# An aggregation-and-experts kernel on eight cores: another start-up order, chunk by chunk

## The chip, the cores and the metric

The kernel runs on the eight cores of one Trainium2 chip, with one program on all of them and no traffic between them. Cores 0 to 3 are one die, cores 4 to 7 the other. The metric is the device time in microseconds of one execution, taken from the slowest core. A core has five engines that run their own instruction streams and wait for each other through semaphores: TensorE (PE in the profile, its weight loads PEld), VectorE (DVE), ScalarE (ACT), GpSimd (POOL), and SyncE (SP), which here only issues transfers.

## The reference

`x` is 4096 x 128, `adj` a 4096 x 4096 matrix with about two nonzero entries in a thousand and a full diagonal, held dense. Everything is float32.

```python
def conv(x, a, eps, W, b):              # three layers
    ax = a @ x
    h = ax + (1.0 + eps[0]) * ax
    for i in range(3):
        h = relu(h @ W[i].T + b[i])
    return h

# x1: the layer norm of x;  x2: an input of its own;  both with the same adj
merged = concatenate((conv(layernorm(x), adj, ...), conv(x2, adj, ...)), axis=1)
x = x + merged @ Wm.T + bm

# then a mixture of experts on the layer norm of the new x
shared = three layers 128-128-128-128
gates = softmax(f @ gW + gb); top 2 of 4 experts, softmax over the two gate values
expert e = three layers 128-128-64-128
x = x + shared + sum of the two chosen experts, weighted
```

Nearly all the arithmetic is `adj @ x1` and `adj @ x2`. The branches are called 0 (the layer norm of x, `z` in the names) and 1 (x2).

## The kernel before

Each core computes 512 of the 4096 result rows. Its part of the adjacency, 512 x 4096, is laid out by the host so that it arrives as 16 **chunks** of 128 x 1024 (512 KB); a chunk holds two **nodes** of 128 columns of the matrix by 512 result rows. Two chunks make a **group** (four nodes, 512 rows of x and of x2, 256 KB each); there are eight groups, 0 to 7. Group g uses chunks 2g and 2g+1. The first four chunks (`CUT = 4`) are loaded and split as halves of 256 KB, one node each, called pieces.

The products are done in the rounded 32-bit format, with every operand split into a high and a low part: `hi = round(a)` on ScalarE, `lo = a - hi` on VectorE. A node and branch then cost three matmuls of 128x512: high by high (L783), low x by high adjacency (L786), high x by low adjacency (L789). 32 nodes, two branches and three products make 192 of them. The low part takes the home of the raw data, so a tile is loaded once and overwritten in place.

For branch 0 each group of x is normalised first: moments on VectorE (L530, L516: four `bn_stats`, a copy, four `bn_aggr`), `var`, `neg_mean`, `rstd` and `shift` on GpSimd (L337 to L354), then four activations on ScalarE (L400), one a node, then the split (`z_hi` L407 on ScalarE, `z_lo` L545 on VectorE). x2 needs the split only (L380, L540).

What sets the order is written out by hand in each engine's program. SyncE issues all loads on one queue, without waits, in the order of the calls of `load_x`, `load_x2` and `load_chunk`. ScalarE and VectorE work through their lists (from L413 and from L571) in order, so an instruction that waits holds back all behind it. TensorE begins with 13 **fillers** (L794), matmuls on a zeroed tile whose result nobody reads, then runs groups 0 and 1 branch by branch: both chunks of branch 1, then both chunks of branch 0, which wait for the group's `z_lo`. With chunk 0 there are two more fillers after each node (`BRIDGE`). From group 2 on it goes chunk by chunk: branch 1, then branch 0. The last two chunks are done for the first half of the result rows first; what is left of them is interleaved with the **tail**. The tail is the rest of the program (the three layers, the merge, the gates and the experts), in the order of four tables, one an engine, which the change leaves alone. Its first step on ScalarE is `scaled_sum` (L443), which waits for branch 0's sum of the first half.

`adj_hi` has six slots (`HI_RING`): the split of chunk c waits until TensorE has used chunk c - 6 in branch 0 (`adj_used`). The loads of the constants and weights come behind chunk 15.

## Time and profile before

| | us |
|---|---|
| median of 3 executions | 83.74 |
| lowest and highest | 83.4, 84.54 |
| the profiled execution, its own time | 83.16 |
| its span on the slowest core (core 0) | 81.4 |
| spans of the eight cores | 80.5 to 81.4 |
| busy: TensorE | 73.9 (91%) |
| busy: VectorE | 56.1 (69%) |
| busy: ScalarE | 52.5 (65%) |
| busy: GpSimd | 26.2 (32%) |
| bytes moved | 14.79 MB, mean 182 GB/s |

The span goes from the first to the last instruction of a core; the execution's own time has some 1.8 us more around it. A busy time is the union of an engine's instructions. In the 40 slices of the page, 2.03 us each, a digit is the busy share in tenths. In a group of the profile the numbers behind the bar are the busy time and the mean duration of one instruction; a duration holds the instruction's latency, so instructions that follow each other closely overlap in the records, and the distance between their starts is what one costs in a row. A load's number "to landing" counts from its issue.

### The profile page before, as it was taken

What the parts mean: (1) busy time and instruction counts of PE and PEld (TensorE: products, weight loads), DVE (VectorE), ACT (ScalarE), POOL (GpSimd) and SP (SyncE); (2) the same over time, 40 slices, a digit from 0 to 9 for tenths busy, and PEclk for the clock granted to TensorE, in tenths of its full rate; (3) what the DMA queues carried; (4) which work ended last, traced back from release to release, by engine and by line L of the source; (5) the groups of instructions that cost most, each with busy time, mean ns of one, the idle gap of its engine ahead of it and who ended that gap; (6) DMA issues with size and microseconds to landing.
All of it is one profiled execution on the core that took longest, in us unless ns stands there. A gap on an engine that the chain in (4) does not pass through costs nothing.

```text
span 81.3 us, 1203 instructions; the slowest of 8 cores (80.5 to 81.4 us)
## 1 busy us (share of the span) xinstructions
PE 73.9 (91%) x371; PEld 56.2 (69%) x371; DVE 56.1 (69%) x184; ACT 52.5 (65%) x103; POOL 26.2 (32%) x50
## 2 busy tenths in 40 slices
PE   3980997998999999999999999999999999999960
PEld 1320463885886788888888888999994685967850
DVE  1271389999888989979995979306466688866250
ACT  6034977299999989999999991042404449695400
POOL 4054005759937071280690000298004022000000
PEclk9999579999999999999999999999999999999999
DMA  1889989999999999999999895100000000000011
GB/s 23 242 149 264 305 249 389 292 249 378 297 327 308 344 295 349 290 357 334 295 318 246 258 316 210 41 0 0 13 0 0 0 0 0 0 0 12 0 65 65
DMA packets 7043, 14.79 MB, mean 182 GB/s; under 512 B 1390, under 2 KB 2044, under 8 KB 7036
## 3 DMA queue, kind: packets, MB, share of 16 engines
q1 hardware_dynamic: 7036, 14.71, 59.3%
q8 instruction: 3, 0.05, 0.2%
q14 instruction: 4, 0.03, 0.1%
HBM read 14.45 MB, written 0.26 MB: 181 GB/s over the span
## 4 chain that ended last, share of the span: by engine, by line
PE 66%; DVE 16%; DMA 7%; ACT 5%; issue 1%; POOL 1%; SPq 1%
PE banks L783 15%; PE banks L786 15%; PE banks L789 15%; DMA adj_raw<-in_adj_dram 7%; PE banks L840 5%; DVE adj_lo L499 4%; PE banks L936 4%; DVE stats L530 3%; PE banks L904 3%; PE banks L854 3%; ACT adj_hi L385 2%; ACT z_raw L400 2%; PE banks L869 2%; DVE mv L516 2%; DVE z_lo L545 1%; DVE stats L510 1%
## 5 line engine op out<-in xcount | busy, mean ns | idle before, releaser
L783 PE MATMUL banks<-adj_hi,z_hi 128*128 128x512 f32 (+1 forms) x72 | 28.4, 394 | 2.7 <-ACT adj_hi L385 2.2
L789 PE MATMUL banks<-adj_lo,z_hi 128*128 128x512 f32 (+1 forms) x72 | 26.8, 372 | 0.4 <-DVE adj_lo L499 0.4
L786 PE MATMUL banks<-adj_hi,z_lo 128*128 128x512 f32 (+1 forms) x72 | 26.9, 373 | 0.0
L783 PEld LDWEIGHTS banks<-adj_hi,z_hi 128*128 128x128 f32 x72 | 13.8, 191 | 6.9 <-issue 2.7
L505 DVE TENSOR_TENSOR adj_lo<-adj_raw,adj_hi 128x1024 fp32r<-128x1024 f32 x12 | 14.7, 1221 | 2.7 <-ACT adj_hi L393 2.7
L789 PEld LDWEIGHTS banks<-adj_lo,z_hi 128*128 128x128 f32 x72 | 13.8, 192 | 3.2 <-DVE adj_lo L499 1.0
L440 ACT ACTIVATE work<-banks,bcol 128x256 f32<-128x256 f32 x22 | 9.7, 473 | 9.1 <-PE banks L840 6.5
L786 PEld LDWEIGHTS banks<-adj_hi,z_lo 128*128 128x128 f32 x72 | 13.9, 193 | 2.1
L337 POOL TENSOR_TENSOR var<-mv,eps 128x4 f32<-128x4 f32 (+1 forms) x10 | 5.0, 500 | 29.9 <-DVE mv L516 29.9
L400 ACT ACTIVATE z_raw<-z_raw,shift,rstd 128x128 f32<-128x128 f32 x32 | 13.1, 480 | 0.0
L393 ACT ACTIVATE adj_hi<-adj_raw 128x1024 fp32r<-128x1024 f32 x12 | 12.4, 1051 | 0.5 <-DMA adj_raw<-in_adj_dram 0.4
L343 POOL TENSOR_TENSOR rstd<-var,mhalf 128x4 f32<-128x4 f32 (+1 forms) x10 | 10.3, 1033 | 0.2
L530 DVE BATCH_NORM_STATS2 stats<-z_raw 128x6 f32<-128x128 f32 x32 | 6.9, 278 | 2.4 <-DMA z_raw<-in_x_dram 2.4
L499 DVE TENSOR_TENSOR adj_lo<-adj_raw,adj_hi 128x512 fp32r<-128x512 f32 x8 | 5.3, 680 | 4.0 <-ACT adj_hi L385 4.0
L840 PE MATMUL banks<-work,w_plain 128*128 128x256 f32 x28 | 7.8, 389 | 0.2
L385 ACT ACTIVATE adj_hi<-adj_raw 128x512 fp32r<-128x512 f32 x8 | 4.9, 625 | 4.4 <-DMA adj_raw<-in_adj_dram 4.4
L794 PE MATMUL banks<-idle 128*128 128x512 bf16 x17 | 6.2, 521 | 1.2 <-DVE idle L570 1.2
L380 ACT ACTIVATE z_hi<-z_raw 128x512 fp32r<-128x512 f32 x8 | 5.0, 624 | 2.8 <-DMA z_raw<-in_x_dram 2.6
L545 DVE TENSOR_TENSOR z_lo<-z_raw,z_hi 128x512 fp32r<-128x512 f32 x8 | 5.4, 671 | 0.5 <-ACT z_hi L407 0.3
L840 PEld LDWEIGHTS banks<-work,w_plain 128*128 128x128 f32 x28 | 4.6, 190 | 1.4 <-ACT work L440 0.8
L540 DVE TENSOR_TENSOR z_lo<-z_raw,z_hi 128x512 fp32r<-128x512 f32 x8 | 5.5, 684 | 0.0
L628 DVE TENSOR_SCALAR work<-banks,bcol 128x256 f32<-128x256 f32 x6 | 2.9, 477 | 3.5 <-PE banks L840 3.5
(85 smaller groups left out, 82.8 us busy)
## 6 DMA issues: line engine op xcount, KB each, us to landing
adj_raw<-in_adj_dram SPq DMA_DIRECT2D x12, 512.0 KB, 15.8
z_raw<-in_x_dram SPq DMA_DIRECT2D x16, 256.0 KB, 10.8
...
```

The source lines that it names most:

```text
L343: nc.gpsimd.tensor_tensor(rstd[:, slot, ts], var[:, slot, ts], mhalf[:, ts], ALU.pow).then_inc(rstd_sem, 1)
L385: nc.scalar.activation(adj_hi[:, c % HI_RING, cols], adj_raw[:, c, cols], ACT.Copy).then_inc(adj_hi_ready, 1)
L393: nc.scalar.activation(adj_hi[:, c % HI_RING, :], adj_raw[:, c, :], ACT.Copy).then_inc(adj_hi_ready, 1)
L400: last = nc.scalar.activation(rows, rows, ACT.Identity, scale=rstd[:, g, t:t + 1], bias=shift[:, g, t:t + 1])
L440: return nc.scalar.activation(dst, src, ACT.Relu, bias=bcol[:, bias_col:bias_col + 1])
L499: nc.vector.tensor_tensor(adj_lo[:, c, cols], adj_raw[:, c, cols], adj_hi[:, c % HI_RING, cols].bitcast(F32), ALU.subtract).then_inc(adj_l ...
L505: nc.vector.tensor_tensor(adj_lo[:, c, :], adj_raw[:, c, :], adj_hi[:, c % HI_RING, :].bitcast(F32), ALU.subtract).then_inc(adj_lo_ready, 1)
L530: last = nc.vector.bn_stats(stats[:, g, t, :], z_raw[:, 0, T * g + t, :])
L783: nc.tensor.matmul(dst, zh, ah, start=start, stop=False)
L786: nc.tensor.matmul(dst, zl, ah, start=False, stop=False)
L789: return nc.tensor.matmul(dst, zh, al, start=False, stop=stop)
L840: return nc.tensor.matmul(dst, wtile(w_plain, k), rhs, start=start, stop=stop)
```

## The change

The diff, without the declaration of the new semaphore `ln_piece_done` and an empty line:

```diff
@@ -25,8 +25,7 @@
 LAST = 2
 CUT = 4
 BY_BRANCH = 2
-WARM_UP = 13
-BRIDGE = 2
+WARM_UP = 26
 LN_EPS = 1e-5
 WROWS = 3 * NEXP + 2
@@ -290,22 +290,20 @@
             load_x(0)
             load_x2(0)
+            load_x(1)
             load_chunk(0)
             load_chunk(1)
-            load_x(1)
+            load_piece(2, 0)
+            load_x(2)
             load_x2(1)
-            load_chunk(2)
-            load_x(2)
+            load_piece(2, 1)
             load_chunk(3)
-            load_x2(2)
-            load_x(3)
             for g in range(BY_BRANCH, XG):
                 load_chunk(CPG * g)
-                if g + 2 < XG:
-                    load_x(g + 2)
+                if g + 1 < XG:
+                    load_x(g + 1)
+                load_x2(g)
                 load_chunk(CPG * g + 1)
-                if g + 1 < XG:
-                    load_x2(g + 1)
             sp.dma_start(bbc[:], bias_bc.partition_broadcast(P)).then_inc(const_landed, 16)
             sp.dma_start(bcol[:], bias_cols).then_inc(const_landed, 16)
             sp.dma_start(brow[:], bias_rows).then_inc(const_landed, 16)
@@ -358,6 +356,7 @@
                                     bbc[:, 0:P].unsqueeze(1).to_broadcast([P, T, P]), ALU.add
                                     ).then_inc(x_bias_ready, 1)
             pool.wait_ge(weights_landed, 32)
+            pool.wait_ge(dve_setup, 3)
             nc.gpsimd.tensor_copy(first_hi[:], w_plain[:, W_FIRST * P:W_COLS]).then_inc(first_hi_ready, 1)
             pool.wait_ge(first_hi_ready, 1)
             nc.gpsimd.tensor_tensor(first_lo[:], w_plain[:, W_FIRST * P:W_COLS], first_hi[:].bitcast(F32),
@@ -401,9 +401,14 @@
                                                 bias=shift[:, g, t:t + 1])
                 last.then_inc(ln_done, 1)
+            def split_z_piece(h):
+                act.wait_ge(ln_piece_done, h + 1)
+                nc.scalar.activation(z_hi[:, 0, CW * h:CW * (h + 1), :], z_raw[:, 0, CW * h:CW * (h + 1), :], ACT.Copy
+                                     ).then_inc(z_hi_ready, 1)
+
             def split_z(g):
-                act.wait_ge(ln_done, g + 1)
+                act.wait_ge(ln_done, g)
                 nc.scalar.activation(x_rows_of(z_hi, 0, g), x_rows_of(z_raw, 0, g), ACT.Copy).then_inc(z_hi_ready, 1)
@@ -412,25 +417,23 @@
             split_x2(0)
             split_piece(0, 0)
-            normalise_x(0)
+            split_z_piece(0)
             split_piece(0, 1)
-            split_z(0)
             split_piece(1, 0)
             split_piece(1, 1)
+            split_z_piece(1)
+            split_piece(2, 0)
+            normalise_x(1)
             split_x2(1)
-            split_piece(2, 0)
             split_piece(2, 1)
             split_piece(3, 0)
+            split_z(1)
             split_piece(3, 1)
-            normalise_x(1)
-            split_z(1)
-            split_x2(2)
             for g in range(BY_BRANCH, XG):
                 split_chunk(CPG * g)
                 normalise_x(g)
+                split_x2(g)
                 split_z(g)
-                if g + 1 < XG:
-                    split_x2(g + 1)
                 split_chunk(CPG * g + 1)
             act.wait_ge(const_landed, 64)
             nc.scalar.activation(id_sel[:], cst[:, 0:C_LOWER], ACT.Copy
@@ -444,13 +447,13 @@
                                             scale=scale[:, 0:1])
             def conv_input(part, _):
-                act.wait_ge(dve_setup, 3)
+                act.wait_ge(dve_setup, 1)
                 act.wait_ge(agg_done[0][part.half], 1)
                 scaled_sum(part).then_inc(conv_in[0][part.half], 1)
             def partial(part, _):
-                act.wait_ge(dve_setup, 3)
+                act.wait_ge(dve_setup, 1)
                 act.wait_ge(agg_done[0][0], 1)
                 scaled_sum(part).then_inc(partial_ready[0], 1)
@@ -540,8 +543,23 @@
                 nc.vector.tensor_tensor(x_rows_of(z_lo, 1, g), x_rows_of(z_raw, 1, g),
                                         x_rows_of(z_hi, 1, g).bitcast(F32), ALU.subtract).then_inc(x2_lo_ready, 1)
+            def normalise_piece(h):
+
+                dve.wait_ge(rstd_ready, 1)
+                for t in range(CW * h, CW * (h + 1)):
+                    rows = z_raw[:, 0, t, :]
+                    last = nc.vector.tensor_scalar(rows, rows, mv[:, 0, t, 0:1], rstd[:, 0, t:t + 1],
+                                                   ALU.subtract, ALU.mult)
+                last.then_inc(ln_piece_done, 1)
+
+            def split_z_piece(h):
+                tiles = slice(CW * h, CW * (h + 1))
+                dve.wait_ge(z_hi_ready, h + 1)
+                nc.vector.tensor_tensor(z_lo[:, 0, tiles, :], z_raw[:, 0, tiles, :],
+                                        z_hi[:, 0, tiles, :].bitcast(F32), ALU.subtract).then_inc(z_lo_ready, 1)
+
             def split_z(g):
-                dve.wait_ge(z_hi_ready, g + 1)
+                dve.wait_ge(z_hi_ready, CPG + g)
                 nc.vector.tensor_tensor(x_rows_of(z_lo, 0, g), x_rows_of(z_raw, 0, g),
                                         x_rows_of(z_hi, 0, g).bitcast(F32), ALU.subtract).then_inc(z_lo_ready, 1)
@@ -571,33 +589,32 @@
             x_stats(0)
             x_moments(0)
             split_x2(0)
+            x_stats(1)
+            x_moments(1)
+            normalise_piece(0)
+            normalise_piece(1)
             split_piece(0, 0)
             split_piece(0, 1)
+            split_z_piece(0)
             split_piece(1, 0)
-            x_stats(1)
-            x_moments(1)
             split_piece(1, 1)
-            split_z(0)
-            split_x2(1)
-            split_piece(2, 0)
-            split_piece(2, 1)
+            split_z_piece(1)
             x_stats(2)
             x_moments(2)
+            split_piece(2, 0)
+            split_x2(1)
+            split_piece(2, 1)
             split_piece(3, 0)
+            split_z(1)
             split_piece(3, 1)
-            x_stats(3)
-            x_moments(3)
-            split_z(1)
-            split_x2(2)
             for g in range(BY_BRANCH, XG):
+                if g + 1 < XG:
+                    x_stats(g + 1)
+                    x_moments(g + 1)
                 split_chunk(CPG * g)
-                if g + 2 < XG:
-                    x_stats(g + 2)
-                    x_moments(g + 2)
+                split_x2(g)
                 split_z(g)
                 split_chunk(CPG * g + 1)
-                if g + 1 < XG:
-                    split_x2(g + 1)
             setup()
             def scaled_sum(part):
@@ -778,6 +795,8 @@
                 zh, zl = z_hi[:, v, CW * c + k, :], z_lo[:, v, CW * c + k, :]
                 ah = by_rows(adj_hi[:, c % HI_RING], k)[:, cols]
                 al = by_rows(adj_lo[:, c], k)[:, cols]
+                if v == 1 and k == 0 and c % CPG == 0:
+                    pe.wait_ge(x2_hi_ready, c // CPG + 1)
                 if c < CUT and v == 1:
                     pe.wait_ge(adj_hi_ready, ready(c, k))
                 nc.tensor.matmul(dst, zh, ah, start=start, stop=False)
@@ -795,24 +814,21 @@
             pe.wait_ge(idle_ready, 1)
             keep_warm(WARM_UP)
-            pe.wait_ge(x2_hi_ready, 1)
             everything = slice(0, ROWS)
-            for g in range(BY_BRANCH):
-                for c in range(CPG * g, CPG * (g + 1)):
-                    for k in range(CW):
-                        aggregate(agg[1], c, 1, k, everything, start=(c == 0 and k == 0), stop=False)
-                        if c == 0:
-                            keep_warm(BRIDGE)
-                pe.wait_ge(z_lo_ready, g + 1)
-                for c in range(CPG * g, CPG * (g + 1)):
-                    for k in range(CW):
-                        ins = aggregate(agg[0], c, 0, k, everything, start=(c == 0 and k == 0), stop=False)
-                    ins.then_inc(adj_used, 1)
-            for c in range(CPG * BY_BRANCH, CHUNKS - LAST):
-                pe.wait_ge(adj_lo_ready, ready(c))
+            for c in range(CPG):
+                for k in range(CW):
+                    aggregate(agg[1], c, 1, k, everything, start=(c == 0 and k == 0), stop=False)
+            for c in range(CPG):
+                pe.wait_ge(z_lo_ready, c + 1)
+                for k in range(CW):
+                    ins = aggregate(agg[0], c, 0, k, everything, start=(c == 0 and k == 0), stop=False)
+                ins.then_inc(adj_used, 1)
+            for c in range(CPG, CHUNKS - LAST):
+                if c >= CUT:
+                    pe.wait_ge(adj_lo_ready, ready(c))
                 for v in (1, 0):
                     if v == 0:
-                        pe.wait_ge(z_lo_ready, c // CPG + 1)
+                        pe.wait_ge(z_lo_ready, CPG + c // CPG)
                     for k in range(CW):
                         ins = aggregate(agg[v], c, v, k, everything, start=False, stop=False)
                 ins.then_inc(adj_used, 1)
@@ -823,7 +839,7 @@
                     if v == 1:
                         pe.wait_ge(adj_lo_ready, ready(c))
                     else:
-                        pe.wait_ge(z_lo_ready, c // CPG + 1)
+                        pe.wait_ge(z_lo_ready, CPG + c // CPG)
                     for k in range(CW):
                         ins = aggregate(agg[v][:, halves[0].cols], c, v, k, halves[0].cols, start=False,
                                         stop=(c == CHUNKS - 1 and k == CW - 1))
```

In words, engine by engine:

- **Loads.** x of group 1 comes third, ahead of the adjacency. Chunks 0 and 1 and the first half of chunk 2 follow directly. From then on x is loaded one group ahead of its adjacency instead of two, and x2 within its own group instead of one ahead, between the group's two chunks.
- **Group 0's x** is normalised by VectorE in two pieces of two nodes (`normalise_piece`), split in the same two pieces, and it waits for `rstd` where ScalarE waited for `shift`. Other groups are normalised by ScalarE as before.
- **Moments** of x are taken one group ahead of its use instead of two, and ahead of the group's adjacency on VectorE.
- **TensorE** runs 26 fillers at the start and none later, and goes chunk by chunk from chunk 2 on. Group 0 stays branch by branch, with a wait for each half of `z_lo`.
- ScalarE's first scaled sums wait for the first step of VectorE's setup instead of the third; GpSimd waits for the third before it splits the experts' weights.

How rows move on SyncE's queue, at the start of the program. `z_raw` at L274 is a group of x, at L277 a group of x2; `adj_raw` 128x512 is a piece, 128x1024 a chunk. Before:

```order
L274 DMA z_raw<-in_x_dram 128x512
L277 DMA z_raw<-in_x_dram 128x512
L280 DMA adj_raw<-in_adj_dram 128x512 x4
L274 DMA z_raw<-in_x_dram 128x512
L277 DMA z_raw<-in_x_dram 128x512
L280 DMA adj_raw<-in_adj_dram 128x512 x2
L274 DMA z_raw<-in_x_dram 128x512
L280 DMA adj_raw<-in_adj_dram 128x512 x2
L277 DMA z_raw<-in_x_dram 128x512
L274 DMA z_raw<-in_x_dram 128x512
L289 DMA adj_raw<-in_adj_dram 128x1024
```

And now:

```order
L274 DMA z_raw<-in_x_dram 128x512
L277 DMA z_raw<-in_x_dram 128x512
L274 DMA z_raw<-in_x_dram 128x512
L280 DMA adj_raw<-in_adj_dram 128x512 x5
L274 DMA z_raw<-in_x_dram 128x512
L277 DMA z_raw<-in_x_dram 128x512
L280 DMA adj_raw<-in_adj_dram 128x512 x3
L289 DMA adj_raw<-in_adj_dram 128x1024
```

Chunk 3's two pieces are the last two of the 128x512 form in both; they stand behind the same number of bytes, and the first whole chunk (chunk 4) has two transfers fewer ahead of it.

How rows move on ScalarE, from its first split to the first whole chunk (L406 and L412 are the new lines of the splits of z; L380 splits x2). Before:

```order
L380 ACTIVATE z_hi<-z_raw 128x512
L385 ACTIVATE adj_hi<-adj_raw 128x512
L400 ACTIVATE z_raw<-z_raw,shift,rstd 128x128 x4
L385 ACTIVATE adj_hi<-adj_raw 128x512
L407 ACTIVATE z_hi<-z_raw 128x512
L385 ACTIVATE adj_hi<-adj_raw 128x512 x2
L380 ACTIVATE z_hi<-z_raw 128x512
L385 ACTIVATE adj_hi<-adj_raw 128x512 x4
L400 ACTIVATE z_raw<-z_raw,shift,rstd 128x128 x4
L407 ACTIVATE z_hi<-z_raw 128x512
L380 ACTIVATE z_hi<-z_raw 128x512
L393 ACTIVATE adj_hi<-adj_raw 128x1024
```

And now:

```order
L380 ACTIVATE z_hi<-z_raw 128x512
L385 ACTIVATE adj_hi<-adj_raw 128x512
L406 ACTIVATE z_hi<-z_raw 128x256
L385 ACTIVATE adj_hi<-adj_raw 128x512 x3
L406 ACTIVATE z_hi<-z_raw 128x256
L385 ACTIVATE adj_hi<-adj_raw 128x512
L400 ACTIVATE z_raw<-z_raw,shift,rstd 128x128 x4
L380 ACTIVATE z_hi<-z_raw 128x512
L385 ACTIVATE adj_hi<-adj_raw 128x512 x2
L412 ACTIVATE z_hi<-z_raw 128x512
L385 ACTIVATE adj_hi<-adj_raw 128x512
L393 ACTIVATE adj_hi<-adj_raw 128x1024
```

Group 0's four normalisations are gone, group 1's stand three pieces of adjacency earlier, and group 1's split of z (L407, now L412) stands between the two pieces of chunk 3.

On VectorE, the stretch that ends with group 1's `z_lo` (L545, now L563). Before:

```order
L516 BN_AGGR mv<-stats 128x2 x4
L499 TENSOR_TENSOR adj_lo<-adj_raw,adj_hi 128x512 x2
L530 BN_STATS stats<-z_raw 128x6 x4
L514 COPY waiter<-stats 128x1
L516 BN_AGGR mv<-stats 128x2 x4
L545 TENSOR_TENSOR z_lo<-z_raw,z_hi 128x512
L540 TENSOR_TENSOR z_lo<-z_raw,z_hi 128x512
```

And now:

```order
L519 BN_AGGR mv<-stats 128x2 x4
L502 TENSOR_TENSOR adj_lo<-adj_raw,adj_hi 128x512
L543 TENSOR_TENSOR z_lo<-z_raw,z_hi 128x512
L502 TENSOR_TENSOR adj_lo<-adj_raw,adj_hi 128x512 x2
L563 TENSOR_TENSOR z_lo<-z_raw,z_hi 128x512
L502 TENSOR_TENSOR adj_lo<-adj_raw,adj_hi 128x512
```

No moments stand between chunk 3's low parts and group 1's `z_lo` any more, and chunk 3's second piece stands behind it.

## Rows read from the trace of the kernel before

**Rows 1.** The page: busy time by engine; DMA's busy tenths in 40 slices.
```profile
PE 73.9 (91%) x371; PEld 56.2 (69%) x371; DVE 56.1 (69%) x184; ACT 52.5 (65%) x103; POOL 26.2 (32%) x50
...
DMA  1889989999999999999999895100000000000011
```

**Rows 2.** Timeline of TensorE: start us, us, instruction, idle before it and its releaser.
```profile
19.85 0.39 PE L786 MATMUL banks<-adj_hi,z_lo 128*128 128x512 f32 x1
20.07 0.39 PE L789 MATMUL banks<-adj_lo,z_hi 128*128 128x512 f32 x1
...
20.54 0.19 PEld L783 LDWEIGHTS banks<-adj_hi,z_hi 128*128 128x128 f32 x1 [0.50 <-DVE z_lo L545]
```

**Rows 3.** Timeline of ScalarE, around 54 us.
```profile
53.94 0.84 ACT L443 ACTIVATE work<-banks,scale 128x256 f32<-128x256 f32 x2 [4.41 <-PE banks L789]
```

**Rows 4.** Spans of the cores.
```profile
core 0: 81.4 us, clock 0.979
```

**Rows 5.** Three adjacency loads of SyncE: last two numbers issue; under it landing.
```profile
L280 SPq DMA_DIRECT2D adj_raw<-in_adj_dram x1: 432/432/432, 2.1 to 2.1; - x1
...
DMA to landing us min/median/max: 6.5/6.5/6.5
...
L280 SPq DMA_DIRECT2D adj_raw<-in_adj_dram x1: 738/738/738, 6.9 to 6.9; - x1
...
DMA to landing us min/median/max: 8.7/8.7/8.7
...
L289 SPq DMA_DIRECT2D adj_raw<-in_adj_dram x1: 660/660/660, 27.9 to 27.9; - x1
...
DMA to landing us min/median/max: 16.8/16.8/16.8
```

**Rows 6.** Timelines of ScalarE, then VectorE, before that restart.
```profile
15.59 1.24 ACT L385 ACTIVATE adj_hi<-adj_raw 128x512 fp32r<-128x512 f32 x2 [1.45 <-DMA adj_raw<-in_adj_dram]
16.73 1.64 ACT L400 ACTIVATE z_raw<-z_raw,shift,rstd 128x128 f32<-128x128 f32 x4
18.40 0.63 ACT L407 ACTIVATE z_hi<-z_raw 128x512 fp32r<-128x512 f32 x1
...
19.83 0.66 DVE L545 TENSOR_TENSOR z_lo<-z_raw,z_hi 128x512 fp32r<-128x512 f32 x1
```

**Rows 7.** Groups of ScalarE (busy us, mean ns); then timeline of VectorE.
```profile
L393 ACT ACTIVATE adj_hi<-adj_raw 128x1024 fp32r<-128x1024 f32 x12 | 12.2, 1048 | 0.3 <-DMA adj_raw<-in_adj_dram 0.3
...
21.01 1.21 DVE L505 TENSOR_TENSOR adj_lo<-adj_raw,adj_hi 128x1024 fp32r<-128x1024 f32 x1
22.15 0.86 DVE L530 BATCH_NORM_STATS2 stats<-z_raw 128x6 f32<-128x128 f32 x4
...
23.40 0.66 DVE L545 TENSOR_TENSOR z_lo<-z_raw,z_hi 128x512 fp32r<-128x512 f32 x1
...
63.04 0.60 DVE L522 TENSOR_SCALAR work<-work,mv,rstd 128x128 f32<-128x128 f32 x2 [0.72 <-POOL rstd L343]
```

**Rows 8.** Timeline of GpSimd.
```profile
5.63 0.48 POOL L337 TENSOR_TENSOR var<-mv,eps 128x4 f32<-128x4 f32 x1 [4.13 <-DVE mv L516]
...
6.21 1.46 POOL L343 TENSOR_TENSOR rstd<-var,mhalf 128x4 f32<-128x4 f32 x1
7.81 0.20 POOL L354 TENSOR_TENSOR shift<-neg_mean,rstd 128x4 f32<-128x4 f32 x1
...
21.11 1.18 POOL L349 TENSOR_TENSOR neg_mean<-zero,mv 128x4 f32<-128x4 f32 x1
```

**Rows 9.** Timeline of TensorE at the start.
```profile
1.23 4.70 PE L794 MATMUL banks<-idle 128*128 128x512 bf16 x13 [1.23 <-DVE idle L570]
...
10.27 0.50 PE L783 MATMUL banks<-adj_hi,z_hi 128*128 128x512 f32 x1 [2.47 <-ACT adj_hi L385]
```

**Rows 10.** Waits on core 4, 16 to 40 us: us in total, times, longest.
```profile
PEld banks L783 <- DVE adj_lo L505: 0.7, 1, 0.7
```

**Rows 11.** Busy time in a stretch, with TensorE's granted clock, DMA share, GB/s.
```profile
11.40:15.00 3.60, 3.60 (x10) 2.47 (x10) 3.57 (x14) 2.27 (x4) 1.68 (x3) 0.53 1.01 324
```

1 line of the change is left out of this document (added).

## The prediction, made before the changed kernel ran

> **What bounds the kernel now.** I read the page first: TensorE is busy for 91% of the span, and from the sixth of the 40 slices to the 22nd the DMA line stands at nine tenths or more [rows 1]. Both are near full in the stream, so a gain has to come from the front, and DMA is the next wall. Then the timeline around the last long wait of TensorE on the slowest core: up to 20.07 us matmuls come 0.22 to 0.23 us apart; the next begins with its weight load at 20.54 us, which waited for the low part of group 1's normalised x (`z_lo`, L545) [rows 2]. From there the chain of waits holds TensorE alone up to the tail. The tail's first step on ScalarE, L443, starts at 53.94 us, 33.40 us after the restart, and the tail lasts to 81.4, 27.45 us [rows 3, 4]. The stream has no other wait of note: 36 of its 192 full-size products lie ahead of the restart and 12 in the tail, and the 144 between take 33.40/144 = 0.232 us each, the spacing of rows 2. I use 0.23. So the span is the restart, plus a stream of fixed length, plus a fixed tail.
>
> Why is the restart so late? Chunk 3's first half lands at 6.9 + 8.7 = 15.6 us [rows 5]. ScalarE splits both halves, only then normalises group 1 (16.73, 1.64 us) and splits it (18.40 to 19.03); VectorE, with the moments of groups 2 and 3 in front, reaches `z_lo` at 19.83 [rows 6]. From landing to restart it is 4.9 us, nearly all of it queueing on two engines.
>
> **The change, part by part, on core 0.**
>
> *Loads.* I count them in units of 256 KB in order of issue. Unit 4 landed at 2.1 + 6.5 = 8.6 us and unit 46 (chunk 14) at 27.9 + 16.8 = 44.7: 0.86 us a unit [rows 5]. Chunk 3's first half is unit 12 before and after, so it still lands at 15.6 us. Chunk 4 ends at unit 15 instead of 17, chunk 14 at 45 instead of 46, chunk 15 at 48 in both. The bytes are the same, and SyncE issues far ahead of the landings in both orders, so the whole stream ends when it did.
>
> *Group 0.* ScalarE loses four normalisations (1.65 us) and splits z in two halves for one whole. A 128x256 split is not in the trace. By a 128x128 step (1.64 us for four, 0.41) and the 128x512 split (0.63), two of them in place of one add 0.2 to 0.6 us; I take 0.4, the middle [rows 6]. On VectorE the extra piece costs a like 0.3. VectorE also gets the four normalisations: its own 128x128 form took 0.60 us for two, so 1.2 us [rows 7]. They start when rstd is there, 6.21 + 1.46 = 7.67 us [rows 8], or behind the moments of x group 1, now unit 3. It lands before unit 4, 8.6 us at the latest [rows 5]; moments take 1.25 us (22.15 to 23.40, rows 7). So the pieces end between 8.9 and 11.1 us. Chunk 0 is now units 4 and 5, and z is first wanted behind 12 matmuls of branch 1, at about 12.5: both ends are covered, and I charge nothing. Were that cover gone, VectorE's 1.2 us would be paid in full.
>
> *Fillers.* The first 13 end at 1.23 + 4.70 = 5.93 us, by then 0.21 us apart [rows 9]; 13 more take 2.8 us and end at about 8.7, while chunk 0's high part is ready at 8.6 + 0.6 = 9.2. They cost nothing unless that chunk comes early. The four bridging fillers lay inside waits for the adjacency (2.5 us before 10.27, rows 9), so dropping them gives nothing by itself.
>
> *Order of TensorE.* Before group 1's `z_lo` TensorE had 36 real matmuls to do; chunk by chunk it has 30, as chunk 3's branch 1 now comes behind chunk 2's branch 0. From 9.2 us, 30 matmuls at 0.23 and about 1 us of pacing by the four pieces end at 17.1. TensorE still waits then, for some 0.6 us, and that is the only cover for a late front.
>
> *The restart.* In the new order ScalarE has group 1 normalised before chunk 3 arrives. Chunk 2's first half is unit 8, 8.6 + 4 x 0.86 = 12.0 us; its split, four normalisations, the split of x2's group 1 and of chunk 2's second half take 0.6 + 1.65 + 0.6 + 0.6 = 3.45 us: free at 15.5. The normalisation needs the shift: GpSimd is free at 8.0 and takes 2.4 us (5.63 to 8.0 for group 0), so 10.4 if x was early, 12.3 if late, both before 12.6 [rows 8]. Then 15.6 + 0.6 (chunk 3) + 0.63 (z) = 16.8; VectorE is through with chunk 3's first low part at 16.9; `z_lo` takes 0.66, and TensorE restarts at 17.6 to 17.8. I take 17.7, 2.84 us earlier, with 6 matmuls more still to do, 6 x 0.23 = 1.38 us. **The sum is 2.84 - 1.38 = 1.46 us.** Group 2's low part of x2 is then ready about 21.6 us for a matmul wanted at 22.0; a margin so thin may cost 0.1 on the slowest core. I take 1.4 us.
>
> *Later in the stream.* In a group of two chunks VectorE needs 1.25 + 2 x 1.14 + 2 x 0.6 = 4.7 us and ScalarE 2 x 1.05 + 1.65 + 2 x 0.57 = 4.9 (rows 7 and, for the 0.57, the two splits in 1.14 us of rows 6), TensorE 24 x 0.23 = 5.5: both keep up. In the old order core 4's weight load waited 0.7 us for a low part of adjacency, behind an x2 loaded a group ahead [rows 10]; that load now comes later and the wait goes. Late next is the end: chunk 14 at unit 45 lands at 43.9 and is followed on ScalarE by 1.05 + 1.65 + 0.57 + 0.57 + 1.05 and on VectorE by 1.2, so chunk 15's low part is there at 50.0, wanted at 52.5 - 18 x 0.115 = 50.4. That is 0.4 us of slack.
>
> *Tail.* Moved, not changed: it starts 1.4 us earlier. ScalarE waits for the first step of VectorE's setup only, TensorE for all three as before; the setup follows chunk 15's low part directly. GpSimd's added wait for the setup delays nothing, for it waits for own x longer.
>
> **A rule against a row.** GpSimd's subtraction `neg_mean` took 1.18 us when it began behind a 1.21 us subtraction of VectorE at 21.01, and both ended at 22.2 to 22.3 [rows 7, 8]. No VectorE row is longer for GpSimd's work, so I charge VectorE nothing. The Trainium skill, SBUF — State Buffer, section "Who interferes with whom", says the two share ports under an exclusive lock: whichever starts first blocks the other entirely. The trace agrees with GpSimd as the loser; VectorE as the loser is rival D.
>
> **The rivals**, against the profiled execution: 83.16 us, its 81.4 us span and 1.8 us around it.
> A, the forecast: 1.4 us less, 81.8. Chance 0.48.
> B, transfers take over. Had a unit taken 0.90 us for 0.86, chunk 14 would land 1.6 us later, at 45.5, and pass the 0.4 us of slack by 1.2. Gain 0.2, or 0.6 where the kernel before suffers from the same; 82.7. For it: DMA's full line, and a median run 0.6 us above the profiled one, which slower transfers could be. Against: the rows give 0.86. Chance 0.30.
> C, slower than before: the clock falls. On core 0, behind the idle stretch before 10.27 us, the granted clock is 0.53 between 11.4 and 15.0 us (half of it is 1.2 GHz), and 10 matmuls fill 3.6 us [rows 11]. That cost nothing, as the wait for `z_lo` came behind it. Now 0.6 us of cover is left up to 17.7, and none behind: 3.4 us at half clock cost 1.7. One fall in the stream turns the 1.4 into +0.3, 83.5; two give +2.0, 85.2. It decides from the first fall behind the restart on the slowest core. Against: fillers reach the first real matmul and no idle stretch above 1 us is left. Chance 0.07.
> D, GpSimd's chain of group 1 blocks VectorE's pieces until 10.1 us: ScalarE, waiting for the first piece ahead of chunk 0's second half, moves everything by up to 1.8 us. +0.4, 83.6. Chance 0.05.
> E, more: the median execution may lose to late adjacency and to the clock what the profiled one did not, and get that back; 1.8 to 2.4 us. Chance 0.10.
>
> **The numbers.** The median before, 83.74, is 0.58 above the profiled run. With A it becomes 83.74 - 1.4 = 82.3 us; B gives 83.3, E 81.3 to 81.9, C 84.0 or more. The range 81.4 to 83.4 holds A, B and most of E. About 2% (82.07 or less) is what a measurement of this kernel can tell. A quarter of A lies there, E wholly and a little of B: faster 0.30. Slower by over 2% needs two falls of the clock, or C with D: 0.03. Within 2%: 0.67.
>
> **What would show it.** In the changed profile: the last wait of TensorE for `z_lo` ends near 17.7 us and is under 1 us long; the tail's first scaled sum on ScalarE stands near 52.5; the tail takes 27.4; no half clock behind 9 us; 26 fillers end before 9.2; no wait for chunk 15's low part near 50. I am wrong if chunk 3's first half lands elsewhere than at 15.6, if waits for low parts of adjacency or x2 open in the middle of the stream, or if the tail changes its length.

## The result and the profile after

| | before | changed |
|---|---|---|
| median of 11 executions, us | 83.74 | 82.42 |
| lowest and highest, us | 83.27, 87.02 | 82.13, 83.1 |
| ratio of the two, 95% interval | | 0.9864 [0.9839, 0.989] |
| profiled execution, its own time, us | 83.16 | 82.89 |
| spans of the eight cores, us | 80.5 to 81.4 | 79.9 to 81.1 |
| first scaled sum of ScalarE, eight cores, us | 53.03 to 53.94 | 52.28 to 53.64 |
| tail from there, us | 27.44 to 27.51 | 27.46 to 27.85 |

The medians of all executions are 1.3 us apart, 1.6%; the ratio, taken from the fast executions alone (before, the seven within 1.5% of the fastest, with a median of 83.55 us; of the changed kernel all 11), says 1.4%, about 1.1 us. The interval lies wholly below 1, so the changed kernel is faster, but by less than 2%. The two profiled executions are only 0.27 us apart, since cores 4 and 7 of the changed one have troubles of their own; it is 0.47 us above its median. So the steps are read on core 0, beside [rows 1 to 8], and cores 4 and 7 apart. Core 0 gained more than most: it had the latest restart before, and its first scaled sum comes 1.3 us earlier, like those of cores 1 and 2, while cores 3 to 6 gain 0.6 to 0.9 us and core 7 gains 0.2. Spans and mean granted clock:

```profile
core 0: 80.2 us, clock 1.000
...
core 4: 81.1 us, clock 1.000
...
core 7: 81.1 us, clock 0.979
```

The page shows fillers in TensorE's first slices, a DMA line that is full for as long as before, and TensorE at 94%:

```profile
PE 75.9 (94%) x380; PEld 56.5 (70%) x380; DVE 58.7 (72%) x189; ACT 50.2 (62%) x100; POOL 31.3 (39%) x50
...
PE   3999999989999999899999999999999999999970
...
DMA  0898999999999999999986896000000000000011
```

**Core 0, TensorE.** The timeline of its weight loads (start us, us, instruction, idle before and releaser):

```profile
17.20 0.19 PEld L802 LDWEIGHTS banks<-adj_hi,z_hi 128*128 128x128 f32 x1 [0.71 <-DVE z_lo L563]
...
21.71 0.19 PEld L802 LDWEIGHTS banks<-adj_hi,z_hi 128*128 128x128 f32 x1 [0.54 <-DVE adj_lo L508]
22.40 0.19 PEld L805 LDWEIGHTS banks<-adj_hi,z_lo 128*128 128x128 f32 x1 [0.51 <-DVE z_lo L543]
```

The first row answers [rows 2]: the wait for group 1's `z_lo` now ends at 17.20, 3.34 us before 20.54, with the same 0.7 us of waiting. The two others are new. At group 2 TensorE waits for the low part of chunk 4 and then for the low part of x2. Such waits stand on cores 0 to 6, on core 5 of 0.18 us only; core 7 is late for another reason. The distance between those three matmuls and their predecessors is 0.68, 0.54 and 0.67 us for the usual 0.23.

The count on core 0: 3.34 us earlier, less six matmuls more (1.38), less what the two new waits add (0.54 and 0.67 for 0.23, so 0.31 + 0.44 = 0.75) gives 1.21 us. The first scaled sum is 1.31 us earlier, 52.63 for 53.94 [rows 3]; the span 1.2, 80.2 for 81.4 [rows 4].

**Core 0, ScalarE and VectorE**, which answer to [rows 6]. Timeline of ScalarE:

```profile
14.52 1.14 ACT L385 ACTIVATE adj_hi<-adj_raw 128x512 fp32r<-128x512 f32 x2
15.56 0.61 ACT L412 ACTIVATE z_hi<-z_raw 128x512 fp32r<-128x512 f32 x1
...
18.47 1.06 ACT L393 ACTIVATE adj_hi<-adj_raw 128x1024 fp32r<-128x1024 f32 x1 [1.77 <-DMA adj_raw<-in_adj_dram]
...
52.63 0.84 ACT L446 ACTIVATE work<-banks,scale 128x256 f32<-128x256 f32 x2 [3.99 <-PE banks L808]
```

Chunk 3's first half, landed at 15.0, is split in the pair that begins at 14.52; z follows at once at 15.56, for group 1 is normalised already. Then ScalarE waits 1.77 us for chunk 4, which lands at 18.4. Timeline of VectorE:

```profile
16.46 0.68 DVE L563 TENSOR_TENSOR z_lo<-z_raw,z_hi 128x512 fp32r<-128x512 f32 x1
...
18.99 0.87 DVE L533 BATCH_NORM_STATS2 stats<-z_raw 128x6 f32<-128x128 f32 x4 [1.25 <-DMA z_raw<-in_x_dram]
...
20.26 1.19 DVE L508 TENSOR_TENSOR adj_lo<-adj_raw,adj_hi 128x1024 fp32r<-128x1024 f32 x1
21.62 0.72 DVE L543 TENSOR_TENSOR z_lo<-z_raw,z_hi 128x512 fp32r<-128x512 f32 x1 [0.18 <-ACT z_hi L380]
```

`z_lo` starts at 16.46 for 19.83. Further on VectorE takes the moments of group 3, whose x lands at 19.0, ahead of chunk 4's low part (20.26) and x2's (21.62, ready at 22.3). These are the two that TensorE waits for.

**Core 4** is one of the two slowest. Two steps at the seam to the tail, on VectorE and then GpSimd:

```profile
51.55 0.34 DVE L580 SCALAR_TENSOR_TENSOR brow_ext<-brow_hi,cst,brow_lo 14x128 fp32r<-14x128 f32 x1
51.82 1.25 DVE L584 TENSOR_SCALAR w_ext<-cst 128x8 fp32r<-128x8 f32 x1
52.99 0.47 DVE L621 TENSOR_SCALAR work<-banks,scale 128x256 f32<-128x256 f32 x1
...
51.68 1.36 POOL L355 TENSOR_TENSOR x_bias<-x_bias,bbc 128x512 f32<-128x512 f32 x1 [5.93 <-DMA x_bias<-in_own_x_dram]
```

`w_ext` takes 1.25 us; on the seven other cores it takes 0.15. It ran inside GpSimd's addition to own x, and the two end together. VectorE's scaled sum follows at 52.99, and this core's tail is 27.85 us. It had lost some 0.7 us before that, in two waits of 0.48 us at 33.1 and 33.7 us, for a low part of the adjacency and then of x2; chunk 8 had landed at 29.8, 0.6 to 1.9 us later than on the others.

**Core 7.** TensorE's timeline from the last fillers, then busy time in two stretches (PE, PEld, DVE, ACT, POOL, granted clock, DMA share, GB/s):

```profile
7.78 0.81 PE L813 MATMUL banks<-idle 128*128 128x512 bf16 x3
10.50 0.47 PE L802 MATMUL banks<-adj_hi,z_hi 128*128 128x512 f32 x1 [1.91 <-ACT adj_hi L385]
...
7.60:11.20 3.60, 1.69 (x8) 0.63 (x6) 2.60 (x13) 1.48 (x4) 1.73 (x4) 1.00 0.95 318
11.20:14.80 3.60, 3.60 (x10) 2.84 (x10) 3.55 (x12) 3.54 (x9) 0.00 (x0) 0.53 1.05 331
```

Its chunk 0 landed at 9.7 us, the others' between 7.9 and 9.1. TensorE idled 1.91 us behind the fillers, began 0.6 to 1.8 us later than the others, and the granted clock then stood at 0.53 of full speed, which is 1.2 GHz for most of the stretch. Its first scaled sum comes at 53.64, 1.0 us behind the eight cores' median of 52.64.

### The profile page after: what moved, and what is told of

The parts are those of the page before. It is cut to its first block, busy times and chain, and to the rows that moved or that the text cites. A ratio compares the mean times of both kernels' runs of the same rounds, so it can differ in the third digit from the quotient of the medians.

```text
span 81.1 us, 1232 instructions; the slowest of 8 cores (79.9 to 81.1 us)
## 1 busy us (share of the span) xinstructions
PE 75.9 (94%) x380; PEld 56.5 (70%) x380; DVE 58.7 (72%) x189; ACT 50.2 (62%) x100; POOL 31.3 (39%) x50
## 4 chain that ended last, share of the span: by engine, by line
PE 49%; DMA 21%; SPq 14%; DVE 5%; ACT 4%; issue 2%; POOL 1%
DMA adj_raw<-in_adj_dram 21%; PE banks L805 9%; PE banks L802 9%; PE banks L808 9%; SPq L280 5%; PE banks L856 5%; PE banks L952 4%; SPq L277 3%; SPq L289 3%; PE banks L920 3%; SPq L274 3%; PE banks L870 3%; ACT z_raw L400 2%; PE banks L885 2%; ACT adj_hi L393 1%
## 5 line engine op out<-in xcount | busy, mean ns | idle before, releaser
L802 PE MATMUL banks<-adj_hi,z_hi 128*128 128x512 f32 (+1 forms) x72 | 27.6, 383 | 0.6 <-DVE z_lo L563 0.3
L335 POOL TENSOR_TENSOR var<-mv,eps 128x4 f32<-128x4 f32 (+1 forms) x10 | 6.8, 679 | 28.0 <-DVE mv L519 28.0
L341 POOL TENSOR_TENSOR rstd<-var,mhalf 128x4 f32<-128x4 f32 (+1 forms) x10 | 12.3, 1231 | 0.2
L400 ACT ACTIVATE z_raw<-z_raw,shift,rstd 128x128 f32<-128x128 f32 x28 | 11.5, 482 | 1.2 <-POOL shift L352 1.2
L813 PE MATMUL banks<-idle 128*128 128x512 bf16 x26 | 7.6, 465 | 1.2 <-DVE idle L588 1.2
L543 DVE TENSOR_TENSOR z_lo<-z_raw,z_hi 128x512 fp32r<-128x512 f32 x8 | 5.5, 693 | 1.6 <-ACT z_hi L380 1.4
L813 PEld LDWEIGHTS banks<-idle 128*128 128x128 bf16 x26 | 2.9, 115 | 5.5 <-issue 2.5
L380 ACT ACTIVATE z_hi<-z_raw 128x512 fp32r<-128x512 f32 x8 | 4.9, 618 | 2.6 <-DMA z_raw<-in_x_dram 2.6
## 6 DMA issues: line engine op xcount, KB each, us to landing
w_plain<-in_weights_dram SPq DMA_DIRECT2D x1, 512.0 KB, 13.9
```

The lines of the kernel that those rows point to most:

```text
L335: nc.gpsimd.tensor_tensor(var[:, slot, ts], mv[:, slot, ts, 1], eps[:, ts], ALU.add).then_inc(var_sem, 1)
L341: nc.gpsimd.tensor_tensor(rstd[:, slot, ts], var[:, slot, ts], mhalf[:, ts], ALU.pow).then_inc(rstd_sem, 1)
L400: last = nc.scalar.activation(rows, rows, ACT.Identity, scale=rstd[:, g, t:t + 1], bias=shift[:, g, t:t + 1])
L802: nc.tensor.matmul(dst, zh, ah, start=start, stop=False)
L813: nc.tensor.matmul(banks[:, 7, :], idle[:, 0:P], idle[:], start=True, stop=True)
```

## The experiments

Three questions: is the gain the earlier restart, or is it that of the fillers, of TensorE's order, or of the move to VectorE alone; what do the clock and the new waits cost; and is core 4's long step GpSimd's work? Each experiment is measured against runs of the kernel before on the same chip, and the ratio is to those. Medians are written as kernel / kernel before; the ratio is estimated apart from them and can differ from their quotient by up to 0.4%.

**1. Fillers alone**, in the kernel before.

```diff
-WARM_UP = 13
-BRIDGE = 2
+WARM_UP = 26
+BRIDGE = 0
```

> The kernel before with the change's fillers alone: 26 at the start, none between chunk 0's products. Theory R (the restart of TensorE behind group 1's z_lo sets the time): that wait stays at about 20 us, nothing moves, ratio 0.995 to 1.005; half-clock stretches may go, and cost nothing there. Rival F (the gain is that of the fillers, through the clock): 0.985 to 0.99, the whole gain of the change. Rival P (chunk-wise order of TensorE): no change either.

83.62 / 83.87 us, ratio 0.9972 [0.9932, 1.0012]. No core's clock falls (in the kernel before it does on cores 0 and 1), and yet the wait for `z_lo` ends at 19.8 to 20.9 us as before. The fillers alone give nothing measurable. TensorE on core 1; then VectorE and GpSimd on core 6 of the same kernel:

```profile
20.48 0.19 PEld L783 LDWEIGHTS banks<-adj_hi,z_hi 128*128 128x128 f32 x1 [0.76 <-DVE z_lo L545]
...
50.89 1.39 DVE L555 TENSOR_TENSOR brow_lo<-brow,brow_hi 14x128 f32<-14x128 f32 x1
52.31 0.73 DVE L558 TENSOR_SCALAR brow_lo<-brow_lo,cst 14x128 f32<-14x128 f32 x1
53.08 1.93 DVE L562 SCALAR_TENSOR_TENSOR brow_ext<-brow_hi,cst,brow_lo 14x128 fp32r<-14x128 f32 x1
...
50.84 1.29 POOL L357 TENSOR_TENSOR x_bias<-x_bias,bbc 128x512 f32<-128x512 f32 x1 [9.39 <-DMA x_bias<-in_own_x_dram]
52.08 0.89 POOL L361 CAST first_hi<-w_plain 128x768 fp32r<-128x768 f32 x1
53.05 1.82 POOL L363 TENSOR_TENSOR first_lo<-w_plain,first_hi 128x768 fp32r<-128x768 f32 x1
```

This profiled execution is 1.2 us above the kernel's median, by core 6 alone, whose span of 83.0 us is 1.5 to 2.2 us above the others'. Its part of x for the last addition (own x) landed at 50.8, so GpSimd's addition and, as the weights were there, its two steps on the first weights ran into VectorE's setup: 1.39, 0.73 and 1.93 us for steps that take 0.28, 0.27 and 0.34 elsewhere. The setup ended at 55.09 and ScalarE's first scaled sum, which waits for all of it in the kernel before, began at 55.12. The kernel before has no wait that keeps GpSimd's two steps behind the setup; the change adds it, and also lets that scaled sum wait for the setup's first step only. Which of the two would have saved this core was not tried.

**2. The change with 13 fillers.**

```diff
-WARM_UP = 26
+WARM_UP = 13
```

> The changed kernel with 13 fillers instead of 26. TensorE is then idle from about 6 us to chunk 0 at 9.2. Theory R with its term for the clock: where the clock falls behind that idle stretch, 3.4 us at half clock meet only 0.6 us of cover, and the core ends some 1.1 us later; on cores where it does not fall, nothing. As the slowest of eight cores counts, ratio to before 0.99 to 1.0 (0.3 to 1.1 us worse than the change's 0.986). Rival F: the same as before or worse, 1.0. Rival P: 0.986, fillers are idle work. Cores with a half-clock stretch and cores without it are to be compared by the start of their first scaled sum.

82.95 / 83.87, ratio 0.986 [0.9801, 0.9919]. TensorE on core 1 and its busy time in a stretch:

```profile
9.87 0.76 PE L802 MATMUL banks<-adj_hi,z_hi 128*128 128x512 f32 x1 [3.60 <-ACT adj_hi L385]
...
8.90:15.70 6.80, 5.83 (x14) 4.56 (x15) 6.15 (x20) 6.55 (x15) 2.68 (x5) 0.50 1.06 293
```

and a weight load on core 7:

```profile
50.73 0.19 PEld L802 LDWEIGHTS banks<-adj_hi,z_hi 128*128 128x128 f32 x1 [0.63 <-DVE adj_lo L508]
```

The clock fell on all eight cores, during or just behind 1.94 to 3.73 us without a matmul: for 3.41 us on cores 0, 2, 6 and 7, for 6.83 us on the others. Cores 0, 2 and 6 reach the scaled sum at 52.49 to 52.68 us, no later than with 26 fillers, and core 7 at 53.26; the others at 53.03 to 53.94. Core 7 is late for another reason: its chunk 15 landed at 46.7 us and TensorE waited for the low part at 50.73, which cost 0.5 us. So a fall of 3.41 us is covered or nearly so on all four cores, since waits are used up in its place: those for `z_lo`, `adj_lo` and x2 made 1.2 us on core 0 of the change (0.68, 0.54 and 0.67, less 0.23 each). One of 6.83 us costs 0.4 to 1.3 against the change's median core. The other executions bear it out: over all four, the 21 cores with one stretch of 3.41 us (mean clock 0.98) have a mean span of 80.0 us, the 11 with 6.83 us (0.96) one of 80.9; the change's cores without a fall have 80.15. The median is no worse than a measurement tells.

**3. The change, but TensorE takes group 1 branch by branch.** It is the old loop over chunks 2 and 3 in front of the new one:

```diff
-            for c in range(CPG, CHUNKS - LAST):
+            for c in range(CPG, CUT):
+                for k in range(CW):
+                    aggregate(agg[1], c, 1, k, everything, start=False, stop=False)
+            pe.wait_ge(z_lo_ready, CPG + 1)
...
+            for c in range(CUT, CHUNKS - LAST):
```

> The changed kernel with TensorE's group 1 put back branch by branch (chunks 2 and 3 of branch 1, then both of branch 0), all else as changed. Rival P (the chunk-wise order brings the gain): 1.0, the gain is lost. Theory R: TensorE then waits for z_lo with 36 products done instead of 30, so it should be up to 1.4 us faster by the restart alone; but the wait for group 2's low part of x2 at about 22.2 us (seen on five cores of the changed kernel) ends at the same time and takes it all back: same as the change, 0.984 to 0.989, with a wait before chunk 4 of 1 us or more on most cores.

82.68 / 83.87, ratio 0.9839 [0.9792, 0.9886], scaled sums at 52.15 to 53.24. The wait for group 1's `z_lo` is gone, and a longer one stands at group 2 on all cores. Core 0:

```profile
21.65 0.19 PEld L802 LDWEIGHTS banks<-adj_hi,z_hi 128*128 128x128 f32 x1 [0.84 <-DVE adj_lo L508]
22.32 0.19 PEld L805 LDWEIGHTS banks<-adj_hi,z_lo 128*128 128x128 f32 x1 [0.48 <-DVE z_lo L543]
```

The first is 0.84 us here for 0.54 in the change. The order of TensorE moves a wait, and with the other parts in place it is worth nothing measurable.

**4. The kernel before, with TensorE chunk by chunk from group 1 on.**

```diff
-            for g in range(BY_BRANCH):
+            for g in range(1):
...
-            for c in range(CPG * BY_BRANCH, CHUNKS - LAST):
-                pe.wait_ge(adj_lo_ready, ready(c))
+            for c in range(CPG, CHUNKS - LAST):
+                if c >= CUT:
+                    pe.wait_ge(adj_lo_ready, ready(c))
```

> The kernel before with only TensorE's order changed: chunk by chunk from chunk 2 on. Theory R: the restart stays at about 20 to 20.5 us, since it hangs on ScalarE's and VectorE's lists, and 6 products more come behind it: slower by 6 x 0.23 = 1.4 us, ratio 1.014 to 1.018. Rival P: faster, 0.985 to 0.995.

85.19 / 83.87, ratio 1.0149 [1.0078, 1.0221]. Core 1:

```profile
19.90 0.19 PEld L783 LDWEIGHTS banks<-adj_hi,z_hi 128*128 128x128 f32 x1 [2.11 <-DVE z_lo L545]
```

The restart stays (19.75 to 20.85 us), with six more matmuls to do behind it. The median rises by 1.3 us: the 1.38 us of the sum, paid in full.

**5. The kernel before, with the new order of loads**, of which the loop's part is:

```diff
                 load_chunk(CPG * g)
-                if g + 2 < XG:
-                    load_x(g + 2)
-                load_chunk(CPG * g + 1)
                 if g + 1 < XG:
-                    load_x2(g + 1)
+                    load_x(g + 1)
+                load_x2(g)
+                load_chunk(CPG * g + 1)
```

> The kernel before with the new order of loads alone; the lists of ScalarE, VectorE and TensorE are the old ones. Theory R (the gain is in the restart of TensorE behind group 1's z_lo, and loads and lists bring it only together): the old lists want x and x2 a group earlier than the new order brings them, so both list engines stand behind late x2 and x loads; z_lo of group 1 at 21 to 22.5 us and further waits at z_lo of group 2 and chunk 5: 1.5 to 2.4 us slower, ratio 1.018 to 1.03. Rival L (the order of loads carries the gain, adjacency simply comes earlier): 0.985 to 0.995.

87.37 / 84.72, ratio 1.0338 [1.0266, 1.041]: worse than both theories had it. Waits on core 3 from 15 to 54 us (total, times, longest):

```profile
ACT z_hi L378 <- DMA z_raw<-in_x_dram: 2.7, 3, 1.6
PEld banks L781 <- DVE z_lo L543: 2.6, 3, 1.2
```

The old lists take x2 of the next group first, which now lands last; the wait for `z_lo` ends at 21.2 to 22.6, and further ones follow to 30 us. Chunk 0 behind x of group 1 leaves TensorE idle for 2.2 to 4.4 us, and the clock falls on every core. That fall is not what costs: it is over by 15.7 us, and TensorE waits for `z_lo` after that on all eight cores.

**6. The change, with the old order of loads**, of which the front is:

```diff
-            load_x(1)
             load_chunk(0)
             load_chunk(1)
-            load_piece(2, 0)
-            load_x(2)
+            load_x(1)
             load_x2(1)
-            load_piece(2, 1)
+            load_chunk(2)
+            load_x(2)
             load_chunk(3)
```

> The changed kernel with the old order of loads. Theory R: VectorE's new list has x of group 1 as its fourth entry, and in the old order that x lands at 10.3 to 11 us, so chunk 0's low part waits some 5 us behind it; restart near 20.9 us with 30 products done: 1.3 to 1.7 us slower than before, ratio 1.014 to 1.022. Rival M (the lists alone carry the gain, chiefly VectorE's normalisation): 0.985 to 0.995.

87.14 / 84.72, ratio 1.0312 [1.0238, 1.0385], again more than expected. Waits on core 1 from 8 to 54 us, the matmul that ends TensorE's wait, and busy time in a stretch:

```profile
DVE stats L535 <- DMA z_raw<-in_x_dram: 5.4, 1, 5.4
ACT z_hi L408 <- DVE z_raw L553: 4.7, 1, 4.7
PEld banks L810 <- DVE adj_lo L504: 4.7, 1, 4.7
...
14.03 0.80 PE L810 MATMUL banks<-adj_lo,z_hi 128*128 128x512 f32 x1 [4.23 <-DVE adj_lo L504]
...
12.80:19.60 6.80, 5.58 (x13) 4.43 (x14) 6.77 (x22) 6.71 (x15) 3.50 (x6) 0.50 1.02 327
```

VectorE waits 5.4 us for x of group 1, which its new list has ahead of the pieces. ScalarE and TensorE wait behind it, TensorE until 13.9 to 14.7 us with two matmuls done, and the clock stands at half for 6.83 us on all eight cores, 3.8 to 6.2 us of them behind that wait. From there TensorE waits no more for `z_lo` or a low part of the adjacency, so every later microsecond is its own. It takes 42.6 to 43.8 us from this restart to the scaled sum; less half of the time at half clock, 40.7 to 40.8 us are left on every core. So the clock cost 1.9 to 3.1 us here, an estimate from these rows, which is most or all of the 2.4 us between the medians.

Neither half of the exchange stands alone: the new loads cost 3% by later waits for `z_lo`, the new lists cost 3% by a long idle stretch and the half clock behind it. With that clock taken off, the new lists with the old loads would be about level with the kernel before, by the same estimate, and so without the gain. Only together do they give it.

**7 and 8. Own x early.** Both are the change with own x loaded ahead of the weights, so that it is there when the setup begins. In the first, GpSimd's addition waits for the setup's first step only (`dve_setup, 1`, shown here), in the second for its end (`dve_setup, 3`).

```diff
+            sp.dma_start(x_bias[:], own_x.rearrange("(p t) f -> p (t f)", t=T)).then_inc(own_x_landed, 16)
             sp.dma_start(w_plain[:, conv_cols], weights[:, conv_cols]).then_inc(conv_weights_landed, 16)
...
             pool.wait_ge(own_x_landed, 16)
+            pool.wait_ge(dve_setup, 1)
```

> The changed kernel with own x loaded ahead of the weights, and GpSimd's sum x_bias started on purpose when VectorE's setup has done its first step, so that both run at once. To be compared with own_miss, which has the same loads. On core 4 of the changed kernel a small write of VectorE's setup (w_ext, 0.15 us elsewhere) took 1.25 us while GpSimd's x_bias ran. Theory K (GpSimd's running instruction holds VectorE back): on all eight cores one step of the setup takes 1 us or more, the setup ends at 52.5 to 53.3 instead of 51.7, the tail starts or runs 0.3 to 0.8 us later: ratio 0.3 to 1% above own_miss. Rival (chance, or the record's error): all steps keep 0.15 to 0.34 us and both kernels take the same time.

> As own_hit, own x ahead of the weights, but GpSimd waits for the third and last step of VectorE's setup before it sums x_bias. Theory K: no step of the setup is longer than 0.4 us on any core, tail 27.4 to 27.6 us on all; time as the changed kernel or 0.1 to 0.3 us below, 0.983 to 0.987. Rival: the same as own_hit.

83.9 and 83.25 / 84.72, ratios 0.9867 [0.9776, 0.9958] and 0.9846 [0.9787, 0.9904]. VectorE and GpSimd on core 7 of the first:

```profile
52.06 1.41 DVE L574 TENSOR_TENSOR brow_lo<-brow,brow_hi 14x128 f32<-14x128 f32 x1
...
52.04 1.28 POOL L356 TENSOR_TENSOR x_bias<-x_bias,bbc 128x512 f32<-128x512 f32 x1 [5.15 <-DVE scale L570]
```

and of the second:

```profile
51.51 0.28 DVE L574 TENSOR_TENSOR brow_lo<-brow,brow_hi 14x128 f32<-14x128 f32 x1
...
52.69 1.29 POOL L356 TENSOR_TENSOR x_bias<-x_bias,bbc 128x512 f32<-128x512 f32 x1 [7.10 <-DVE w_ext L585]
```

In the first one step of the setup takes 1.41 us (1.26 on core 5) on all eight cores, in the second none takes over 0.35. The tails are 27.49 to 27.9 and 27.44 to 27.64 us. That GpSimd's addition holds VectorE back is shown. The price is small, up to 0.4 us of tail: VectorE's first scaled sum otherwise starts 1.4 to 1.5 us ahead of ScalarE's, and here still 0.2 to 0.7 us ahead. The medians are 0.65 apart, but their intervals overlap.

**9. The change once more**, as a control for the next three.

> The changed kernel once more, as the measure for the three that run with it. Ratio to before 0.984 to 0.989; on most cores a wait for x2's low part of group 2 near 22.2 us and the first scaled sum on ScalarE at 52.3 to 52.7.

83.13 / 84.3, ratio 0.9866 [0.9807, 0.9925]. Here the kernel before took 84.3 us for 83.74, and in the changed one transfers landed later: chunk 15 at 46.7 to 47.0 us on seven cores (45.3 to 45.8 in the profile after). Its scaled sums come at 52.75 to 53.73 us, 0.9 us later in the median. As both kernels are slower, the gain is the same.

**10. Group 0 normalised on ScalarE in two pieces**, behind chunk 0's first split; VectorE's two calls are gone.

```diff
             split_piece(0, 0)
+            normalise_piece(0)
+            normalise_piece(1)
             split_z_piece(0)
```

> The changed kernel with group 0's normalisation back on ScalarE, in the same two pieces, behind its first split of adjacency; all else as changed. Theory R: ScalarE has 1.65 us more to do between 9 and 15.5 us, where it has no idle time in the changed kernel, so it reaches group 1's z a microsecond late: mean first scaled sum 0.6 us later than in the changed kernel, worst cores 1 us, ratio 0.992 to 0.998. Rival (it is idle work there, the gain is all in the orders): as the changed kernel, 0.984 to 0.989.

84.37 / 84.3, ratio 0.9971 [0.9927, 1.0015], 1.24 us behind the control. ScalarE, then TensorE, on core 1:

```profile
8.99 1.64 ACT L408 ACTIVATE z_raw<-z_raw,shift,rstd 128x128 f32<-128x128 f32 x4
...
11.51 0.19 PEld L810 LDWEIGHTS banks<-adj_hi,z_hi 128*128 128x128 f32 x1 [1.45 <-ACT adj_hi L385]
```

The four activations stand between chunk 0's halves, and the weight load for the second waits up to 1.45 us; 1.1 us pass without a matmul, on all eight cores. Just behind this stretch the clock falls on cores 1, 3 and 4 (3.41 us), and within it on core 7 (6.83 us), which had idled 1.3 us shortly before as well. These four reach the scaled sum at 54.02 to 55.66 us; the four without a fall at 52.61 to 53.81, about where the control's eight are (52.75 to 53.73). So the wait itself is covered by the later ones; what costs is the clock behind it. The other executions say the same: over all twelve, the 48 cores without a fall have a mean span of 81.0 us, as in the control (80.9), the 42 with one stretch of 3.41 us 81.8, and the 6 with 6.83 us 83.3.

**11. Group 2 normalised ahead of chunk 4's split**, in the wait that was 1.77 us on core 0:

```diff
             for g in range(BY_BRANCH, XG):
+                if g == BY_BRANCH:
+                    normalise_x(g)
                 split_chunk(CPG * g)
-                normalise_x(g)
+                if g > BY_BRANCH:
+                    normalise_x(g)
```

> The changed kernel with one step moved: ScalarE normalises group 2 ahead of chunk 4's split instead of behind it. In the changed kernel ScalarE idles up to 1.8 us before chunk 4 lands at 18.4, and normalises, then splits x2 of group 2, for which TensorE waits at 22.2 us. Theory R (that wait is the last that sets the stream's start): x2's low part comes before 22 us, the wait shrinks, first scaled sum 0.2 to 0.3 us earlier on the cores that had it: 0.3% below the changed kernel. Rival (the slowest of eight cores is made by late loads elsewhere): no difference to be measured.

83.72 / 84.3, ratio 0.9894 [0.984, 0.9948]: no gain over the control, so a miss. Weight loads on core 0, then VectorE:

```profile
21.95 0.19 PEld L805 LDWEIGHTS banks<-adj_hi,z_hi 128*128 128x128 f32 x1 [0.30 <-DVE adj_lo L511]
22.56 0.19 PEld L808 LDWEIGHTS banks<-adj_hi,z_lo 128*128 128x128 f32 x1 [0.42 <-DVE z_lo L546]
...
19.44 0.88 DVE L536 BATCH_NORM_STATS2 stats<-z_raw 128x6 f32<-128x128 f32 x4 [1.21 <-DMA z_raw<-in_x_dram]
...
20.71 1.19 DVE L511 TENSOR_TENSOR adj_lo<-adj_raw,adj_hi 128x1024 fp32r<-128x1024 f32 x1
21.82 0.69 DVE L546 TENSOR_TENSOR z_lo<-z_raw,z_hi 128x512 fp32r<-128x512 f32 x1
```

In the control these two waits were 0.83 and 0.49 us on core 0, so they are shorter, but they have not gone. ScalarE is early, yet VectorE takes group 3's moments first, whose x landed at 19.4, and comes to chunk 4's low part at 20.71. What is left at group 2 is VectorE's list behind a landing; that list was not changed by itself.

**12. Both:** experiment 11's edit, and GpSimd's addition behind the whole setup.

```diff
             pool.wait_ge(own_x_landed, 16)
+            pool.wait_ge(dve_setup, 3)
```

> The step of after_norm2, and GpSimd's sum x_bias held back until VectorE's setup is through. Theory K with R: no step of the setup above 0.4 us on any core, tail 27.4 to 27.6 everywhere, and the wait at 22.2 us shorter: 0.3 to 0.5% below the changed kernel, and fewer slow executions. Rival: as after_norm2 or as the changed kernel.

83.45 / 84.3, ratio 0.9867 [0.9806, 0.9927]. All steps of the setup are short and the tails are 27.46 to 27.64, but so they are in the control, where own x landed too late to matter, and the time is the control's. No kernel tried here beats the change by more than a measurement tells.

## Why the prediction held, and where it did not

**The bound and the path: right.** Span = restart + stream + tail holds. On core 0 the restart was 17.20 us for a predicted 17.7 (17.0 to 18.1 on the cores that wait there), the scaled sum 52.63 for 52.5, the tail 27.62 for 27.4; the median 82.42 for 82.3. That loads and lists make the gain together is shown by experiments 5 and 6, and experiment 4 shows the 1.38 us of six matmuls at their price.

**Two terms were mis-sized, with opposite signs, so some of the nearness is luck.** The restart came 0.5 us earlier, as chunk 3's first half landed at 15.0 for 15.6. "A margin so thin may cost 0.1" was wrong: it cost 0.75 on core 0. I had x2's low part ready at 21.6 us; 21.62 is when its subtraction started, behind group 3's moments, and it was ready at 22.3. The wait for chunk 4's low part in front of it I had not listed at all. The gain of 1.46 in the sum stands as 3.34 - 1.38 - 0.75 = 1.21. The forecast also took 1.4 us off a median of three, 83.74; by the ratio the gain is about 1.1 us.

**Its own signs of being wrong came, in small.** Chunk 3's first half landed elsewhere than at 15.6. Waits for x2's low part opened in the middle of the stream, at 33.7 us on core 4 and at 27.5 and 33.1 us on core 6. The tail grew on five cores, by 0.1 to 0.2 us on cores 0 to 3 and by 0.4 on core 4.

**Fillers and order of TensorE: nothing, as said** (experiments 1 and 3). But "fillers reach the first real matmul and no idle stretch above 1 us is left" was wrong: chunk 0 landed between 7.9 and 9.7 us, and core 7 idled 1.91 us.

**Rival C, the clock: place right, price wrong.** It fell in the change on core 7 alone. I charged 1.7 us against 0.6 of cover. The waits at group 2 are cover too: with 13 fillers a fall of 3.41 us cost little or nothing on all four cores that had one, one of 6.83 us 0.4 to 1.3 us. In experiment 10, with a fall later on and slower transfers, four cores came 0.2 to 1.9 us behind the slowest without a fall.

**Rival D: mechanism right, place wrong, and a step of the forecast falls with it.** "No VectorE row is longer for GpSimd's work, so I charge VectorE nothing" does not hold. The pieces were not hit, but the setup was, on core 4, and experiments 7 and 8 turn the effect on and off. GpSimd's added wait "delays nothing": so it is, and it also keeps GpSimd's two long steps on the weights off the setup, on which they ran in core 6 of experiment 1. What that wait is worth is not shown; it was not taken out of the change by itself.

**Rival B, transfers: not borne out in the median, but its place is real.** Transfers that landed 1.4 us later in experiment 9 left the gain as it was. The wait for chunk 15's low part near 50 us, which B names, does not stand in the change; it stands on single cores of experiments 2, 7, 8, 11 and 12, of up to 0.8 us, where the last chunk landed late. **Rival E, more: no.** The gain is 1.1 to 1.3 us, not 1.8 to 2.4.

**Later in the stream:** core 4's wait for a low part of the adjacency of [rows 10] is gone from its place; two of 0.48 us at 33.1 and 33.7 came on that core where a chunk landed late. Open is why chunk 8 landed late there, and how much of the median's gain comes from cores with such single delays.
